# Turning all twelve blocks of probabilities of a head by DMA instead of eight: latent attention on eight cores

## The chip, the cores and the metric

The program runs on all 8 cores of one Trainium2 chip. Each core computes 256 of the 2048 output rows, with the keys and values of its whole sequence; the cores exchange nothing. The metric is the device time of the slowest core in microseconds. Before the change it is 226.9 us, the median of 3 runs (226.68 to 227.49).

## The reference, cut to what matters

Four layers follow one another, each added to the residual: a linear attention, a gated feed-forward layer, an attention with latent keys, and the feed-forward layer again. The change lies in the third, whose core is

```python
scores = jnp.einsum('bhqd,bhkd->bhqk', q, k) * attn_scale
scores = jnp.where(causal[None, None], scores, -jnp.inf)
probs = jax.nn.softmax(scores, axis=-1)
out = jnp.einsum('bhqk,bhkd->bhqd', probs, v)
```

with 16 heads and 1024 keys. The products with the weights of the values and of the output are folded into one matrix ahead of this stage, so a head's product `probs x v` is taken with 64 latent columns.

## The kernel before, in words

Every engine has its own program, written out by hand; engines meet only at semaphores. The order in which an engine's instructions stand in the code is the order in which they run. The four layers are four stages; the third begins some 125 us into the span and ends near 208 us.

A core owns two tiles of 128 queries. The first tile (i = 0) may look at the first 512 keys (4 blocks of 128), the second tile (i = 1) at all 1024 (8 blocks); 12 blocks a head. Per head h:

- TensorE multiplies queries and keys (`scores`, L1646 to L1662), tile 1 first: six products of 512 columns, then three for tile 0. Each product is done three times, with high and low parts of the operands.
- VectorE finds the negated maximum: a reduction over the half of tile 1 that needs no mask (`whole_half`, L1362), the other half with its mask (`masked_half`, L1371), and the first tile with its mask.
- ScalarE takes the exponentials (`exps`, L1525), with the row sums. Tile 1 is exponentiated in place in PSUM, tile 0 into the SBUF tile `probs`.
- The probabilities must be turned before they can be multiplied with the values, and are split in a high and a low part of 16 bits. For tile 1 this is done in rows: ScalarE copies the high part to `rows_hi` (L1544), VectorE subtracts to get `rows_lo` (L1387), and SyncE issues one DMA transpose for each of them (L1245), 8 blocks into `p_hi` and `p_lo`. For tile 0, TensorE turns the four blocks (`turn_probs`, L1675), ScalarE copies the high part out of PSUM (`probs_hi`, L1534) and VectorE subtracts (`probs_lo`, L1379).
- TensorE multiplies with the values (`values`, L1694), three heads later, and VectorE keeps the scaled output (`keep_output`, L1394). `PT = 3` turned buffers make the distance possible; `rows_hi` and `rows_lo` have two buffers each.
- The queries are made two heads ahead (`query`, L1643), copied out by ScalarE (`copy_query`, L1511) and split by GpSimd.

So in VectorE's turn of head h stand: reduction and masked half of h, low rows of h - 1, kept output of h - 3, masked first tile of h, low part of h - 1. The last head is turned wholly by TensorE, because nothing is left to cover a DMA. SyncE's queue holds nothing but these transposes during the stage.

PSUM has 8 banks. Scores of tile 1 use two pairs, scores of tile 0 use one bank (banks[4]), queries another (banks[5]), the turned first tile a third (banks[6]), the output banks[7].

Of the kernel before, what the change touches and what calls it, by code (L numbers as in the profile page):

```python
# [16 lines left out]
F16 = mybir.dt.float16  # L17
ALU = mybir.AluOpType
# [3 lines left out]
P = 128  # L22
# [1111 lines left out]
def latent_attention_and_ffn(L):  # L1134
    nc = L.nc
    with ExitStack() as ctx:
# [26 lines left out]
        probs = L.w_proj.rearrange("p h n -> p (h n)")[:, 0:2 * BLOCKS * P].rearrange("p (h n) -> p h n", h=2)  # L1163
# [4 lines left out]
        rows_hi, rows_lo = (L.o[:, n:n + S].bitcast(F16).rearrange("p (h k) -> p h k", h=2)  # L1168
                            for n in (NOWN * H * RKV, NOWN * H * RKV + S))
# [18 lines left out]
        rows_hi_done, rows_lo_done = sem("rows_hi_done"), sem("rows_lo_done")  # L1188
# [19 lines left out]
        s_b = [[L.banks[4].unsqueeze(1)] * 2, [L.pair[0][:, :, :], L.pair[1][:, :, :]]]  # L1208
        q_b = L.banks[5]
        pt_b = [L.banks[0], L.banks[1], L.banks[6]]  # L1210
        o_b = L.banks[7]
# [6 lines left out]
        minus_one, minus_one_set = sb("minus_one", [P, NOWN]), sem("minus_one_set")  # L1218

        LAST = H - 1  # L1220
        on_pe = lambda h: (GROUPS - 1,) if h < LAST else (0, 1, GROUPS - 1)
        counted = lambda h, g: h + 1 + (on_pe(h).index(g) if h == LAST else 0)
        turns = lambda h: 16 * (h // 2 + 1)

# [12 lines left out]
        def _(sp):  # L1237
            for h in range(LAST):
                at = slice(0, TPB)
# [78 lines left out]
        def _(dve):  # L1318
# [57 lines left out]
            def probs_lo(h, g):  # L1376
                blocks = slice(g * PER, (g + 1) * PER)
                dve.wait_ge(p_hi_done, counted(h, g))
                nc.vector.tensor_tensor(p_lo[:, h % PT, blocks, :], pt_b[g].rearrange("p (k n) -> p k n", n=P),  # L1379
                                        p_hi[:, h % PT, blocks, :], ALU.subtract).then_inc(p_lo_done, 1)  # L1380

            def probs_rows_lo(h):

                dve.wait_ge(rows_hi_done, h + 1)
                if h >= 2:
                    dve.wait_ge(lo_turned[h % 2], turns(h - 2))
                nc.vector.tensor_tensor(rows_lo[:, h % 2, :], s_b[1][h % 2].rearrange("p a n -> p (a n)"),  # L1387
                                        rows_hi[:, h % 2, :], ALU.subtract
                                        ).then_inc(rows_lo_done, 1)
# [48 lines left out]
            for g in on_pe(LAST):  # L1438
                probs_lo(LAST, g)
# [20 lines left out]
        def _(act):  # L1460
# [53 lines left out]
            def exps(h, i):  # L1514
# [3 lines left out]
                if h == 0 and i == 0:  # L1518
                    act.wait_ge(absorbed.c_products, absorbed.NG)
                if h >= 2 and i == 0:  # L1520
                    act.wait_ge(pt_done, h - 1)
                src = s_b[i][h % 2]
                at = slice(first_block[i] * P, (first_block[i] + len(groups_of[i]) * PER) * P)
                dst = src if i == 1 and h < LAST else probs[:, h % 2, at].rearrange("p (a w) -> p a w", w=BANK)
# [4 lines left out]
            def probs_hi(h, g):  # L1529
                blocks = slice(g * PER, (g + 1) * PER)  # L1530
                act.wait_ge(pt_done, counted(h, g))
                if h >= PT:
                    act.wait_ge(pv_done, NOWN * (h - PT + 1))
                nc.scalar.activation(p_hi[:, h % PT, blocks, :], pt_b[g].rearrange("p (k n) -> p k n", n=P), ACT.Copy  # L1534
                                     ).then_inc(p_hi_done, 1)

            def probs_rows_hi(h):

                act.wait_ge(exp_done[1], h + 1)
# [4 lines left out]
                nc.scalar.activation(rows_hi[:, h % 2, :], s_b[1][h % 2].rearrange("p a n -> p (a n)"), ACT.Copy).then_inc(rows_hi_done, 1)  # L1544
# [294 lines left out]
```

## Time and profile before

| | |
|---|---|
| median of 3 runs | 226.9 us |
| the profiled execution | 227.97 us, span 226.2 us on the slowest core |
| spans of the 8 cores | 225.0 to 226.2 us |
| busy share of the span | PE 93%, DVE 69%, ACT 57%, POOL 41% |
| granted TensorE clock in the stage | 1.00 |
| DMA in the stage | 30 transposes, about 124 GB/s |

The shares are means over four stages. In the slices of the page that hold the heads (the 25th to the 34th of 40), VectorE shows 9 tenths throughout, TensorE 9 in all but one, ScalarE 8 to 9, and the DMA engines 4 to 9.

### The profile page before, as it was taken

To read this page: it belongs to the slowest core of one execution; us is meant where nothing else is said; L and a number is where in the kernel's file an instruction comes from. 1 tells how busy PE (TensorE), PEld (TensorE's weight loads), DVE (VectorE), ACT (ScalarE), POOL (GpSimd) and SP (SyncE) were. 2 spreads that over 40 slices of the span, in tenths; PEclk is the share of its full clock that TensorE was granted. 3 is DMA by queue.
4 is the path that set the end of the run, shared out by engine and by line. 5 is a ranking of instruction groups with operands and counts; after the bars stand their busy time and mean duration, and the time that the engine had idled before them with its cause. 6 is when DMAs were issued, how large, how long until landed. Compare 5 with 4: busy or idle time off the path is not lost.

```text
span 226.2 us, 4888 instructions; the slowest of 8 cores (225.0 to 226.2 us)
## 1 busy us (share of the span) xinstructions
PE 210.1 (93%) x1787; PEld 180.8 (80%) x1787; DVE 156.7 (69%) x393; ACT 128.6 (57%) x270; POOL 91.9 (41%) x157
## 2 busy tenths in 40 slices
PE   6769999888999999999999988999999999799994
PEld 6559988686888988887788666888888987699893
DVE  3655321896578365667879679999999999674453
ACT  2532766635534333344375379899899898643351
POOL 4417399443020000900465636775766745102000
PEclk9997999999999999999999999999999999999998
DMA  6979695001993000000000014959969799500001
GB/s 140 271 205 198 122 212 122 2 4 32 313 269 131 0 0 3 0 1 0 4 0 0 3 44 100 135 120 148 91 149 143 83 145 141 116 4 0 3 0 46
DMA packets 54776, 19.80 MB, mean 88 GB/s; under 512 B 44384, under 2 KB 54752, under 8 KB 54752
## 3 DMA queue, kind: packets, MB, share of 16 engines
q1 hardware_dynamic: 54752, 19.49, 44.6%
q8 instruction: 14, 0.23, 0.5%
q14 instruction: 10, 0.08, 0.1%
HBM read 11.36 MB, written 0.26 MB: 51 GB/s over the span
## 4 chain that ended last, share of the span: by engine, by line
DVE 24%; PE 18%; issue 5%; DMA 2%; POOL 1%; ACT 1%; DVEq 0%; POOLq 0%
DVE wide L1387 7%; DVE pair L1371 5%; DVE b_half_min L1362 4%; PE pair L1096 3%; DVE b_p_lo L1379 3%; PE pair L1754 2%; DMA b_p_lo<-wide 2%; PE pair L1611 2%; PE one L759 2%; PE one L1105 2%; PE one L1694 1%; PE pair L772 1%; DVE b_neg_max L1371 1%; DVE wide L1394 1%; PE pair L1600 1%
## 5 line engine op out<-in xcount | busy, mean ns | idle before, releaser
L1660 PE MATMUL pair<-b_kq 128*128 128x512 f32 x144 | 40.3, 405 | 2.2 <-DVE wide L1387 1.8
L1660 PEld LDWEIGHTS pair<-b_kq 128*128 128x128 f32 x144 | 24.7, 189 | 6.7 <-POOL b_kq L1282 1.5
L165 POOL TENSOR_TENSOR ln_var_eps<-ln_mv,eps 128x1 f32<-128x1 f32 (+3 forms) x13 | 2.6, 199 | 57.3 <-DVE ln_mv L158 57.2
L1694 PEld LDWEIGHTS one<-b_v,b_p_hi 128*128 128x128 f16 x384 | 17.4, 98 | 5.3 <-issue 5.3
L1694 PE MATMUL one<-b_v,b_p_hi 128*128 128x64 f16 x384 | 19.1, 193 | 1.4 <-DMA b_p_lo<-wide 1.4
L1525 ACT ACTIVATE pair<-pair,b_neg_max 128x1024 f32<-128x1024 f32 x15 | 16.3, 1088 | 5.8 <-DVE b_neg_max L1371 5.8
L1694 PE MATMUL one<-b_v,b_p_lo 128*128 128x64 f16 x192 | 18.5, 193 | 0.0
L1387 DVE TENSOR_TENSOR wide<-pair,wide 128x1024 f16<-128x1024 f32 x15 | 18.3, 1220 | 0.0
L967 PE MATMUL pair<-f_xt_hi,gu_hi 128*128 128x512 f32 x44 | 17.6, 400 | 0.3 <-ACT f_xt_hi L923 0.3
L930 ACT ACTIVATE f_gate<-pair,gate_s 128x512 f32<-128x512 f32 (+1 forms) x12 | 8.3, 689 | 16.8 <-PE pair L967 16.8
L967 PE MATMUL pair<-f_xt_hi,gu_lo 128*128 128x512 f32 x44 | 17.4, 396 | 0.0
L1694 PEld LDWEIGHTS one<-b_v,b_p_lo 128*128 128x128 f16 x192 | 17.0, 98 | 0.0
L873 DVE SCALAR_TENSOR_TENSOR f_hid<-pair,up_s,f_gate 128x512 f32<-128x512 f32 (+1 forms) x12 | 9.0, 748 | 9.5 <-ACT f_gate L930 9.5
L1544 ACT ACTIVATE wide<-pair 128x1024 f16<-128x1024 f32 x15 | 15.4, 1024 | 0.0
L933 ACT ACTIVATE f_h_hi<-f_hid 128x512 fp32r<-128x512 f32 (+1 forms) x12 | 7.6, 631 | 12.8 <-DVE f_hid L873 12.8
L1371 DVE CUSTOM_DVE_ANT_0 pair<-pair,mask,b_half_min 128x512 f32<-128x512 f32 x16 | 12.1, 759 | 2.7 <-PE pair L1660 0.5
L982 PE MATMUL one<-dn_hi,f_h_hi 128*128 128x256 f32 x48 | 13.5, 287 | 0.1
L967 PE MATMUL pair<-f_xt_lo,gu_hi 128*128 128x512 f32 x44 | 13.5, 395 | 0.0
L1290 POOL TENSOR_TENSOR b_r_sum<-b_row_sum,b_minus_one 128x2 f32<-128x2 f32 x16 | 11.1, 697 | 5.6 <-ACT wide L1525 5.6
L1280 POOL CAST b_kq<-b_q_raw 128x256 fp32r<-128x256 f32 x14 | 5.6, 399 | 19.1 <-ACT b_q_raw L1511 19.1
L982 PE MATMUL one<-dn_lo,f_h_hi 128*128 128x256 f32 x48 | 13.2, 281 | 0.0
L1525 ACT ACTIVATE wide<-pair,b_neg_max 128x512 f32<-128x512 f32 (+1 forms) x17 | 12.1, 711 | 1.0 <-DVE b_neg_max L1371 1.0
(221 smaller groups left out, 625.7 us busy)
## 6 DMA issues: line engine op xcount, KB each, us to landing
wide<-in_w_proj SPq DMA_DIRECT2D x1, 2048.0 KB, 13.7
wide<-in_w_dq_nope_t SPq DMA_DIRECT2D x1, 1536.0 KB, 8.1
x_res<-in_x SPq DMA_DIRECT2D x3, 256.0 KB, 6.6
wide<-in_gate_t SPq DMA_DIRECT2D x2, 320.0 KB, 6.3
wide<-in_up_t SPq DMA_DIRECT2D x2, 320.0 KB, 4.3
wide<-in_down_t SPq DMA_DIRECT2D x1, 640.0 KB, 6.1
w_dk<-in_w_dk_nope_t SPq DMA_DIRECT2D x1, 512.0 KB, 9.6
w_dv<-in_w_dv_t SPq DMA_DIRECT2D x1, 512.0 KB, 11.3
```

Of the source, the lines that this page charges most:

```text
L873: nc.vector.scalar_tensor_tensor(out=hid[rows, t % 2, :], in0=up[rows, :], scalar=L.up_s[rows, t:t + 1], in1=gate[rows, t % 2, :], op0=ALU ...
L930: nc.scalar.activation(gate[to, t % 2, :], g_b[t % 2][rows, :], ACT.Silu, scale=L.gate_s[rows, t:t + 1]).then_inc(gated, 1)
L967: mm = nc.tensor.matmul(dst, wt[:, kk, w], xt[:, kk, chunk(c)], start=(part == 0 and kk == 0 and n == 0), stop=(part == 1 and kk == KD - 1))
L982: mm = nc.tensor.matmul(y_of(i), h[:, t, i * P:(i + 1) * P], w[:, t, :], start=(t == 0 and n == 0 and i % 2 == 0), stop=(t == FT and n == ...
L1290: nc.gpsimd.tensor_tensor(r_sum[:, h % PT, :], row_sum[:, h % PT, :], minus_one[:, :], ALU.pow).then_inc(r_sum_done, 1)
L1362: nc.vector.tensor_reduce(half_min[:, h % 2:h % 2 + 1], s_b[1][h % 2][:, 0, :], AX_X, ALU.min).then_inc(half_min_done, 1)
L1371: nc.vector.tensor_tensor_reduce(out=s, in0=s, in1=L.mask[:, :, :].rearrange("p r n -> p (r n)"), scale=1.0, scalar=half_min[:, h % 2:h % ...
L1387: nc.vector.tensor_tensor(rows_lo[:, h % 2, :], s_b[1][h % 2].rearrange("p a n -> p (a n)"), rows_hi[:, h % 2, :], ALU.subtract).then_inc( ...
L1525: nc.scalar.activation(dst, src, ACT.Exp, scale=-1.0, bias=neg_max[:, h % 2, i:i + 1], accum_out=row_sum[:, h % PT, i:i + 1]).then_inc(exp ...
L1544: nc.scalar.activation(rows_hi[:, h % 2, :], s_b[1][h % 2].rearrange("p a n -> p (a n)"), ACT.Copy).then_inc(rows_hi_done, 1)
L1660: mm = nc.tensor.matmul(s_b[i][h % 2][:, a, :], q[:, h % 2, own], keys[:, a * CH:(a + 1) * CH], start=(n == 0), stop=(n == len(terms) - 1))
L1694: mm = nc.tensor.matmul(dst, pr[:, h % PT, first_block[i] + k, :], v16[:, k, v:v + RKV], start=(k == 0 and n == 0), stop=(k == last and n ...
```

## The change

Heads 0 to 12 turn all 12 blocks by DMA. Both tiles' exponentials stay in PSUM, ScalarE copies the high rows of both (`probs_rows_hi(h, i)`), VectorE subtracts both (`probs_rows_lo(h, i)`), and the two DMA transposes of a head have 12 blocks instead of 8. The bank that held the turned first tile becomes a second buffer for its scores. Heads 13 and 14 still turn the first tile on TensorE, into the query bank (`kept_pt_b`), and head 15 is turned by TensorE as before. The orders on TensorE, VectorE and ScalarE are written anew around it. The rows take 1.5 times the room, and `probs` moves within the same large tile.

```diff
-        s_b = [[L.banks[4].unsqueeze(1)] * 2, [L.pair[0][:, :, :], L.pair[1][:, :, :]]]
+        s_b = [[L.banks[4].unsqueeze(1), L.banks[6].unsqueeze(1)], [L.pair[0][:, :, :], L.pair[1][:, :, :]]]
+        BY_PE = LAST - 2
+        turned_to = lambda h, g: pt_b[g] if h == LAST else kept_pt_b
...
-                    sp.wait_ge(rows_done, h + 1)
-                    sp.dma_start_transpose(turned[:, h % PT, at, :], rows[:, h % 2, :]).then_inc(signal[h % 2], 16)
+                    sp.wait_ge(rows_done[1], h + 1)
+                    if h < BY_PE:
+                        sp.wait_ge(rows_done[0], h + 1)
+                    n = BLOCKS if h < BY_PE else TPB
+                    sp.dma_start_transpose(turned[:, h % PT, 0:n, :], rows[:, h % 2, 0:n * P]).then_inc(signal[h % 2], 16)
...
-            def probs_rows_lo(h):
-
-                dve.wait_ge(rows_hi_done, h + 1)
+            def probs_rows_lo(h, i):
+
+                dve.wait_ge(rows_hi_done[i], h + 1)
                 if h >= 2:
                     dve.wait_ge(lo_turned[h % 2], turns(h - 2))
...
-            whole_half(0)
             latents_lo(TPB - 2)
             latents_lo(TPB - 1)
+            whole_half(0)
...
                 whole_half(h)
                 masked_half(h, 1)
-                probs_rows_lo(h - 1)
+                probs_rows_lo(h - 1, 1)
+                masked_half(h, 0)
+                if h - 1 < BY_PE:
+                    probs_rows_lo(h - 1, 0)
+                else:
+                    probs_lo(h - 1, GROUPS - 1)
                 if h >= 3:
                     keep_output(h - 3)
-                masked_half(h, 0)
-                probs_lo(h - 1, GROUPS - 1)
...
                 for i in (0, 1) if h == 0 else (1, 0):
-                    if h >= 1 and i == 0:
+                    if i == 0 and h > BY_PE:
                         probs_hi(h - 1, GROUPS - 1)
+                    exps(h, i)
+                    if h >= 1 and i == 1 and h < LAST:
                         if h + 2 < H:
                             copy_query(h + 2)
-                    exps(h, i)
+                        probs_rows_hi(h, 1)
...
-                if h >= 1 and i == 0:
-                    pe.wait_ge(exp_done[0], h)
+                if i == 0 and h >= BY_PE + 2:
+                    pe.wait_ge(exp_done[0], h - 1)
                 elif h >= 2:
-                    pe.wait_ge(rows_lo_done, h - 1)
+                    pe.wait_ge(rows_lo_done[i], h - 1)
...
                     scores(h, 1)
-                    if h >= 3:
-                        values(h - 3, 1)
-                        values(h - 3, 0)
-                    turn_probs(h - 1, 0)
+                    if h > BY_PE:
+                        turn_probs(h - 1, 0)
                     scores(h, 0)
                 if h + 2 < H:
                     query(h + 2)
+                if h >= 3:
+                    values(h - 3, 1)
+                    values(h - 3, 0)
```

VectorE in a steady head, from the low rows of the head before to the next reduction. `wide` is the large tile that holds rows and outputs, `pair` and `one` are PSUM banks, `ISA` is the masked minimum and the reading of its result. Before:

```order
L1387 TENSOR_TENSOR wide<-pair,wide 128x1024 [waits b_lo1_turned,b_rows_hi_done]
L1394 TENSOR_TENSOR wide<-one,b_r_sum 128x2x64 [waits b_r_sum_done,b_pv_done]
L1371 ISA pair,b_neg_max<-pair,mask 128x512 [waits b_s0_done]
L1371 ISA b_neg_max 128x1
L1379 TENSOR_TENSOR b_p_lo<-one,b_p_hi 128x512 [waits b_p_hi_done]
L1362 TENSOR_REDUCE b_half_min<-pair 128x1 [waits b_s1_done]
```

And with the change:

```order
L1398 TENSOR_TENSOR wide<-pair,wide 128x1024 [waits b_lo1_turned,b_rows_hi1_done]
L1379 ISA pair,b_neg_max<-pair,mask 128x512 [waits b_s0_done]
L1379 ISA b_neg_max 128x1
L1398 TENSOR_TENSOR wide<-one,wide 128x512 [waits b_lo1_turned,b_rows_hi0_done]
L1404 TENSOR_TENSOR wide<-one,b_r_sum 128x2x64 [waits b_r_sum_done,b_pv_done]
L1370 TENSOR_REDUCE b_half_min<-pair 128x1 [waits b_s1_done]
```

The low part of turned blocks has become a second, shorter subtraction of rows that waits for a transpose, and the kept output has moved behind it.

ScalarE at heads 13 and 14, from the exponential of head 13's second tile (the first row) on. Before:

```order
L1525 ACTIVATE pair,b_row_sum<-pair,b_neg_max 128x1024 [waits b_r_sum_done,b_max1_done]
L1534 ACTIVATE b_p_hi<-one 128x512 [waits b_pv_done,b_pt_done]
L1511 ACTIVATE b_q_raw<-pair,row_scale 128x256 [waits b_q_lo_done,b_q_done]
L1525 ACTIVATE wide,b_row_sum<-pair,b_neg_max 128x512 [waits b_pt_done,b_r_sum_done,b_max0_done]
L1544 ACTIVATE wide<-pair 128x1024 [waits b_hi1_turned,b_exp1_done]
L1525 ACTIVATE pair,b_row_sum<-pair,b_neg_max 128x1024 [waits b_r_sum_done,b_max1_done]
L1534 ACTIVATE b_p_hi<-one 128x512 [waits b_pv_done,b_pt_done]
L1525 ACTIVATE wide,b_row_sum<-pair,b_neg_max 128x512 [waits b_pt_done,b_r_sum_done,b_max0_done]
L1544 ACTIVATE wide<-pair 128x1024 [waits b_hi0_turned,b_exp1_done]
```

And with the change:

```order
L1536 ACTIVATE pair,b_row_sum<-pair,b_neg_max 128x1024 [waits b_r_sum_done,b_max1_done]
L1524 ACTIVATE b_q_raw<-pair,row_scale 128x256 [waits b_q_lo_done,b_q_done]
L1554 ACTIVATE wide<-pair 128x1024 [waits b_hi1_turned,b_exp1_done]
L1536 ACTIVATE wide,b_row_sum<-one,b_neg_max 128x512 [waits b_r_sum_done,b_max0_done]
L1536 ACTIVATE pair,b_row_sum<-pair,b_neg_max 128x1024 [waits b_r_sum_done,b_max1_done]
L1554 ACTIVATE wide<-pair 128x1024 [waits b_hi0_turned,b_exp1_done]
L1544 ACTIVATE b_p_hi<-pair 128x512 [waits b_pv_done,b_pt_done]
L1536 ACTIVATE wide,b_row_sum<-pair,b_neg_max 128x512 [waits b_r_sum_done,b_max0_done]
```

The copy of the turned first tile (`b_p_hi`), which came right after the exponential of the second tile, now stands behind the copy of the long rows; the long rows stand ahead of the first tile's exponential.

VectorE at the opening of the stage: `b_kq` is the low part of the last two key tiles. Before:

```order
L1362 TENSOR_REDUCE b_half_min<-pair 128x1 [waits b_s1_done]
L1350 TENSOR_TENSOR b_kq<-pair,b_kq 128x128 [waits b_k_hi_done] x2
L1371 ISA pair,b_neg_max<-pair,mask 128x512 [waits b_s0_done]
L1371 ISA b_neg_max 128x1
L1371 ISA pair,b_neg_max<-pair,mask,b_half_min 128x512 [waits b_half_min_done,b_s1_done]
```

And with the change:

```order
L1358 TENSOR_TENSOR b_kq<-pair,b_kq 128x128 [waits b_k_hi_done] x2
L1370 TENSOR_REDUCE b_half_min<-pair 128x1 [waits b_s1_done]
L1379 ISA pair,b_neg_max<-pair,mask 128x512 [waits b_s0_done]
L1379 ISA b_neg_max 128x1
L1379 ISA pair,b_neg_max<-pair,mask,b_half_min 128x512 [waits b_half_min_done,b_s1_done]
```

The first reduction has moved behind the keys.

## Rows read from the trace of the kernel before

**Rows 1.** The head of the page.
```profile
span 226.2 us, 4888 instructions; the slowest of 8 cores (225.0 to 226.2 us)
```

**Rows 2.** Busy time by stretch: heads 2, 3, then 4 to 13; POOL, clock, DMA behind.
```profile
137.35:141.36 4.01, 3.53 (x20) 2.66 (x19) 3.85 (x8) 3.64 (x8) 2.87 (x6) 1.00 0.58 131
141.36:145.41 4.05, 4.05 (x55) 3.49 (x54) 3.90 (x10) 3.68 (x8) 2.82 (x6) 1.00 0.88 100
145.41:187.33 41.92, 41.92 (x541) 36.29 (x540) 40.48 (x82) 37.51 (x71) 27.55 (x49) 1.00 0.94 130
```

**Rows 3.** Timeline of VectorE in head 3: start, length in us, engine, line, instruction.
```profile
144.00 0.28 DVE L1394 TENSOR_TENSOR wide<-one,b_r_sum 128x128 f32<-128x128 f32 x1
144.20 0.69 DVE L1371 CUSTOM_DVE_ANT_0 pair<-pair,mask 128x512 f32<-128x512 f32 x1
144.81 0.69 DVE L1379 TENSOR_TENSOR b_p_lo<-one,b_p_hi 128x512 f16<-128x512 f32 x1
```

**Rows 4.** Timeline of VectorE in head 6, a steady one.
```profile
153.78 0.69 DVE L1362 TENSOR_REDUCE b_half_min<-pair 128x1 f32<-128x512 f32 x1
...
155.29 1.22 DVE L1387 TENSOR_TENSOR wide<-pair,wide 128x1024 f16<-128x1024 f32 x1
...
156.43 0.28 DVE L1394 TENSOR_TENSOR wide<-one,b_r_sum 128x128 f32<-128x128 f32 x1
...
156.69 0.70 DVE L1371 CUSTOM_DVE_ANT_0 pair<-pair,mask 128x512 f32<-128x512 f32 x1
...
157.31 0.69 DVE L1379 TENSOR_TENSOR b_p_lo<-one,b_p_hi 128x512 f16<-128x512 f32 x1
```

**Rows 5.** Timeline of TensorE in the same head: four transposes, then scores.
```profile
155.32 0.64 PE L1675 MATMUL one<-ident,wide 128*128 128x128 f32 x4
...
155.71 0.94 PE L1660 MATMUL pair<-b_kq 128*128 128x512 f32 x3
```

**Rows 6.** Timeline of ScalarE in the same head.
```profile
155.47 1.09 ACT L1525 ACTIVATE pair<-pair,b_neg_max 128x1024 f32<-128x1024 f32 x1 [0.32 <-DVE b_neg_max L1371]
...
156.57 0.59 ACT L1534 ACTIVATE b_p_hi<-one 128x512 f16<-128x512 f32 x1
...
158.31 1.02 ACT L1544 ACTIVATE wide<-pair 128x1024 f16<-128x1024 f32 x1
```

**Rows 7.** The tile view of the low transposes: issue in ns (min/median/max), landing in us.
```profile
L1245 SPq DMA_TRANSPOSE b_p_lo<-wide x15: 1231/1262/1973, 136.1 to 194.6; - x15
...
DMA to landing us min/median/max: 2.7/3.0/5.6
```

**Rows 8.** DMA queues from 133.34 to 195.65 us, then from 160 to 164 us: packets, MB.
```profile
q8 instruction: 6, 0.10, 1.0%
q14 instruction: 4, 0.03, 0.3%
...
q8 instruction: 1, 0.02, 3.0%
...
b_p_lo<-wide SPq DMA_TRANSPOSE x1, 5.0
```

**Rows 9.** Timeline of VectorE and TensorE at the opening of the stage.
```profile
126.78 0.68 DVE L1362 TENSOR_REDUCE b_half_min<-pair 128x1 f32<-128x512 f32 x1
127.37 0.54 DVE L1350 TENSOR_TENSOR b_kq<-pair,b_kq 128x128 fp32r<-128x128 f32 x2
...
127.71 0.96 PE L1660 MATMUL pair<-b_kq 128*128 128x512 f32 x3 [0.43 <-DVE b_kq L1350]
```

**Rows 10.** Timeline of the end (VectorE, SyncE, TensorE), and the waits of TensorE.
```profile
192.96 1.22 DVE L1387 TENSOR_TENSOR wide<-pair,wide 128x1024 f16<-128x1024 f32 x1
...
194.64 1.31 SPq L1245 DMA_TRANSPOSE b_p_lo<-wide  x1
...
197.98 0.22 PE L1694 MATMUL one<-b_v,b_p_hi 128*128 128x64 f16 x2
...
PE one L1694 <- DMA b_p_lo<-wide: 1.4, 1, 1.4
```

More of the change, by code:

```diff
@@ L1162, in latent_attention_and_ffn @@
         BLOCKS = TPB + HALF
[L1163 removed]
+        ROWS = BLOCKS * P
+        probs = L.o[:, NOWN * H * RKV + 2 * ROWS:NOWN * H * RKV + 4 * ROWS].rearrange("p (h n) -> p h n", h=2)
         p_hi = sb("p_hi", [P, PT, BLOCKS, P], F16)
@@ L1187, in latent_attention_and_ffn @@
         pt_done, p_hi_done, p_lo_done = sem("pt_done"), sem("p_hi_done"), sem("p_lo_done")
-        rows_hi_done, rows_lo_done = sem("rows_hi_done"), sem("rows_lo_done")
+        rows_hi_done, rows_lo_done = ([sem(f"rows_{n}{i}_done") for i in range(NOWN)] for n in ("hi", "lo"))
         hi_turned, lo_turned = ([sem(f"{n}{i}_turned") for i in range(2)] for n in ("hi", "lo"))
@@ L1218, in latent_attention_and_ffn @@
         minus_one, minus_one_set = sb("minus_one", [P, NOWN]), sem("minus_one_set")
+        columns = lambda i: slice(first_block[i] * P, (first_block[i] + len(groups_of[i]) * PER) * P)
         LAST = H - 1
-        on_pe = lambda h: (GROUPS - 1,) if h < LAST else (0, 1, GROUPS - 1)
-        counted = lambda h, g: h + 1 + (on_pe(h).index(g) if h == LAST else 0)
         turns = lambda h: 16 * (h // 2 + 1)
+        BY_PE = LAST - 2
+        turned_to = lambda h, g: pt_b[g] if h == LAST else kept_pt_b
+        counted = lambda h, g: h - BY_PE + 1 + (g if h == LAST else 0)
         own_ffn = OwnFfn(L, norm, x_added, kq, ctx)
@@ L1431, in _ @@
                 masked_half(h, 1)
-                probs_rows_lo(h - 1)
+                probs_rows_lo(h - 1, 1)
[4 more added lines that the diff above has]
+                    probs_lo(h - 1, GROUPS - 1)
                 if h >= 3:
                     keep_output(h - 3)
-                masked_half(h, 0)
-                probs_lo(h - 1, GROUPS - 1)
             keep_output(H - 3)
-            for g in on_pe(LAST):
+            for g in range(GROUPS):
                 probs_lo(LAST, g)
@@ L1517, in exps @@
                     act.wait_ge(r_sum_done, h - PT + 1)
[L1518 to L1521, printed above, removed]
+                if h >= BY_PE + 2 and i == 0:
+                    act.wait_ge(pt_done, counted(h - 2, GROUPS - 1))
                 src = s_b[i][h % 2]
-                at = slice(first_block[i] * P, (first_block[i] + len(groups_of[i]) * PER) * P)
-                dst = src if i == 1 and h < LAST else probs[:, h % 2, at].rearrange("p (a w) -> p a w", w=BANK)
+                in_place = h < (BY_PE if i == 0 else LAST)
+                dst = src if in_place else probs[:, h % 2, columns(i)].rearrange("p (a w) -> p a w", w=BANK)
                 nc.scalar.activation(dst, src, ACT.Exp,
@@ L1665, in turn_probs @@
                 pe.wait_ge(exp_done[i], h + 1)
[L1666 to L1672 removed]
+                if i == 1:
+                    pe.wait_ge(rows_lo_done[1], LAST)
+                elif h == BY_PE:
+                    pe.wait_ge(q_copied, H - EARLY)
+                elif h < LAST:
+                    pe.wait_ge(p_lo_done, counted(h - 1, GROUPS - 1))
+                for g in groups_of[i]:
                     for n in range(PER):
                         k = g * PER + n
[L1675 removed]
+                        mm = nc.tensor.transpose(turned_to(h, g)[:, n * P:(n + 1) * P], probs[:, h % 2, k * P:(k + 1) * P],
                                                  L.ident[:, :])
@@ L1689, in values @@
                 for k in range(last + 1):
-                    if k % PER == 0 and (i == 0 or h == LAST):
+                    if k % PER == 0 and (h == LAST or i == 0 and h >= BY_PE):
                         pe.wait_ge(p_lo_done, counted(h, groups_of[i][k // PER]))
```

42 lines of the change are left out of this document (19 added, 23 removed).

## The prediction

> **What bounds the kernel now.** Read the page's head first [rows 1], then the busy time by stretch: the reader is to see that heads 4 to 13 take 41.92 us for ten heads, 4.19 us each, that TensorE is busy in all 41.92 of them and VectorE in 40.48, while ScalarE has 37.51 and leaves 0.44 us a head [rows 2]. Two engines are near their limit, so the next view is the timeline, to tell which one sets the 4.19. Head 3 is the key: it has the same instructions, but takes 4.05 us [rows 2]. There VectorE's masked minimum follows the kept output by 0.20 us (144.00 to 144.20) [rows 3], and the low part of the probabilities (144.81) is followed by the next head's reduction at 145.41, 0.60 later [rows 2, 3]. In a steady head the same two steps take 0.26 (156.43 to 156.69) and 0.66 (157.31 to 157.97, which is 153.78 + 4.19) [rows 4]. The two differences, 0.12, are nearly the whole of 4.19 - 4.05 = 0.14. Both instructions wait for scores: TensorE starts the scores of the head's first tile at 155.71 and runs 0.94, to 156.65; VectorE goes on at 156.69 [rows 4, 5]. So VectorE could do a head in 4.05; TensorE, with no gap at all, holds it at 4.19. The four transposes of the first tile stand in that TensorE row: from 155.32 to the scores at 155.71, 0.39 us [rows 5].
>
> **The change, part by part.**
>
> *TensorE, heads 0 to 12.* Four transposes leave: 4.19 - 0.39 = 3.80 us a head. The scores of the first tile get a second buffer, and the products with the values move to the end of the head. Nothing is added. TensorE then waits for VectorE, by 4.05 - 3.80 = 0.25 us a head.
>
> *VectorE.* 512 columns less a copy of themselves are subtracted as before (0.69), now into rows instead of turned blocks: same source type, same output type, same length. The kept output moves behind it; its values are there, since TensorE does them right after the query. Heads 4 to 13 should take 4.05: 10 x 0.14 = 1.4 us saved. Bounds: 0 if something else holds 4.19, and not more than 1.4, because every VectorE instruction stays. I take 1.4, the value of the nearest head. For heads 1 and 2, which keep no output, the floor is 4.05 - 0.20 = 3.85; head 2 takes 4.01 [rows 2], because its low part waits for a copy that comes after the transposes, and head 1 is taken to be like it. Two heads x 0.16 = 0.3 saved.
>
> *ScalarE.* One 512-column copy leaves (0.59 at 156.57 [rows 6]) and one of the same length comes, so its 3.75 us a head stays and is covered by VectorE's 4.05. The order is new: the copy of the long rows (1.02 [rows 6]) goes ahead of the second exponential. That costs nothing while ScalarE has 0.3 us a head to spare, save in head 14 (below).
>
> *Start.* Two low parts of keys now go ahead of the first reduction. Now the reduction begins at 126.78, the low parts at 127.37, and TensorE's scores stand still 0.43 us for the first of them, to 127.71 [rows 9]. Without the reduction in front (a step of 0.59) that wait goes; next late is TensorE's own preceding transpose. The first softmax hangs on these scores: 0.4 saved. Bounds 0 and 0.59.
>
> *End.* Heads 13 and 14 are still turned by TensorE, and their copy on ScalarE now stands behind the copy of the long rows. Behind head 14's reduction: exponential at +1.69 (155.47 - 153.78), 1.10 to the next instruction (156.57 - 155.47), long rows 1.02, copy 0.59, so the copy is ready at 4.40 [rows 4, 6]. VectorE would want it at 1.51 + 1.14 + 0.61 = 3.26 [rows 3, 4]: it waits 1.1 us, and the next reduction comes at 4.40 + 0.60 + 0.20 = 5.20. Queued behind that wait are a kept output, head 15's reduction and its long low rows; these end at 5.20 + 1.51 + 1.22 = 7.93, the last transpose goes out then, and with 3.0 us to landing [rows 7] the products of head 14 start at 10.9. Before, they start at 197.98, 10.65 after head 14's reduction at 187.33 [rows 2, 10]: the last low rows began at 192.96, their DMA at 194.64. So the end costs 0.2, although 1.1 is waited: before, the low DMA left 0.46 late, behind a long issue of the high one (192.96 + 1.22 = 194.18 against 194.64), and TensorE stood still 1.4 us for a landing [rows 10].
>
> *DMA.* Each transpose grows from 8 to 12 blocks. Issue takes 1.26 us now [rows 7]; at half as much again 1.89, twice is 3.8 and fits into 4.05. Not shown before is how soon 12 blocks land. Bounds: 3.0 as now, and 1.5 x 3.0 = 4.5; I take 3.0 + 0.63 = 3.6, only the issue growing, since the landing of two transposes already overlaps. The low one of a head now goes out behind the short rows, at 1.51 + 1.14 + 0.61 + 0.69 = 3.95 after the reduction, and its rows are written again two heads later at 8.10 + 1.51 = 9.61: 5.66 us to land. 3.6 fits. But it can be late: instruction packets travel on the same engines, 6 of 16 KB and 4 of 8 KB in this stage, and in a window with one of them the low transpose took 5.0; the worst took 5.6, against 3.0 [rows 7, 8]. That is 2.0 to 2.6 more, so 5.6 to 6.2: on average 0.2 too late, not at all or 0.6 at the ends. If a quarter of the ten packets meet a low transpose early enough to cost the whole delay, 2.5 x 0.2 = 0.5, which I take. The high transposes have ScalarE's reserve in front of them.
>
> The Trainium skill ("DMA: Bandwidth & Descriptors", section "Anatomy of one DMA") fits a transfer on another path as 2.0 us and bytes over 436 GB/s: by it four blocks more cost 0.3 and not 0.63, 12 blocks land at 3.3, and the 0.5 shrinks to about 0.2. The rows' 3.0 for 8 blocks stands above the 2.6 that the fit gives, so I stay with the rows.
>
> The Trainium skill ("VectorE: DVE Perf Modes", section "The three transpose paths") speaks against the change: 1.3 us for a 128 x 128 block by DMA, 0.39 by TensorE, and it advises TensorE. One after the other, 24 blocks would take 31 us a head. The trace does not bear that out as a rate: 16 blocks a head already pass within 4.19 us, and four TensorE blocks take 0.39 together [rows 5].
>
> **Sum.** -0.4 - 0.3 - 1.4 + 0.2 + 0.5 = -1.4. The profiled execution took 227.97 us (span 226.2 [rows 1] and 1.8 around it); it would take 226.6. The median, 226.9, is 1.1 below that execution; with the same change it is **225.5 us**.
>
> **Rivals.**
>
> *Landings decide (slower).* If 12 blocks land in 4.5 us, the low transposes that meet an instruction packet land at 6.5 or later, 0.85 past the 5.66; with half of the ten packets, five times: 4.2 instead of 0.5. Place: the low rows of every head on VectorE, waiting for the transposes of two heads before. It decides from a landing of 5.66 on. For it: the 5.0 and 5.6 of now, and DMA engines that carry half as much again. Against it: in before only one instruction waits for them, 1.4 us, a product at the end [rows 10]. Result -1.9 + 4.2 = +2.3: 229.2.
>
> *The stage keeps 4.19.* Something that TensorE covers now (a wait from ScalarE's new order, the two extra waits of each subtraction) holds the head. For it: ScalarE has the smallest reserve. Against it: head 3 ran 4.05 with the same load on it. Then 1.4 is not won: -0.5 + 0.5 = 0: 226.9.
>
> *A packet at the end.* The last low transpose has no slack: the products of head 14 wait for it. If an instruction packet meets it, 2.0 to 2.6 come on top. TensorE's instructions are fewer, so packets fall elsewhere than now. Result 225.5 + 2.3 = 227.8.
>
> That the change does not do what it says is excluded: the order shows the transposes gone and 26 DMAs of 12 blocks in place.
>
> **How the numbers follow.** Forecast 0.55, with its own range 224.4 to 226.4 (landings that cost nothing and a start of 0.59, against landings at 6.2); landings 0.18; stage unchanged 0.15; packet at the end 0.12. What a measurement can tell here is about 0.5%, 1.1 us: faster means below 225.8. Of the forecast three quarters lie there (0.41), and a little of the others (0.02): faster 0.43. Landings and half of the packet's case with its dearer end are above 228.0: slower 0.23. Same 0.34. The range leaves out one in ten on either side: from 224.3, where nothing of the 0.5 is lost and the end gains, to 228.8, most of the landings' case.
>
> **What would show it.** Right: VectorE's reductions 4.05 apart in heads 4 to 13, TensorE with gaps of 0.2 to 0.3 us that end by VectorE's long low rows; head 14 about 5.2 long, VectorE idle 1.1 for ScalarE's copy; scores of head 0 0.4 earlier. Wrong: VectorE idle before the low rows for a DMA (landings), reductions still 4.19 apart, an issue longer than 2.0 us, or TensorE standing still over 2 us before head 14's products.

## The result: 0.5% slower, and the profile after

The changed kernel takes 228.9 us (median of 8 runs, 227.93 to 245.8), the kernel before 227.6 us in 8 runs on the same chip. The ratio is 1.0052, 95% interval [1.0031, 1.0073]: slower by half a per cent, where 225.5 us and faster were forecast. Medians include single executions of 240 us and more, at a lower clock, which come with both kernels; ratios leave these out.

The page of the profiled execution (228.5 us), its head and the granted clock in 40 slices, against [rows 1]:

```profile
span 226.8 us, 4784 instructions; the slowest of 8 cores (223.7 to 226.8 us)
...
PEclk9979999999999999999999999999999999699999
```

The 6 in the 35th slice is new: it lies at the end of the stage. Busy time by stretch on the same core, head 3, heads 4 to 13 and head 14, then from the reduction of head 15 to the values of head 13 and from there to the values of head 14 (columns as in [rows 2]: length, busy time of PE, PEld, DVE, ACT, POOL, granted clock, DMA share, GB/s):

```profile
139.74:143.79 4.05, 4.05 (x52) 3.59 (x51) 3.90 (x10) 3.96 (x9) 3.06 (x6) 1.00 1.53 171
143.79:184.93 41.14, 39.74 (x501) 34.50 (x501) 39.14 (x82) 37.69 (x71) 27.53 (x49) 1.00 1.12 194
184.93:190.20 5.27, 4.33 (x51) 2.98 (x51) 4.05 (x10) 4.18 (x9) 1.79 (x3) 1.00 1.01 224
...
190.20:194.55 4.35, 2.40 (x44) 1.99 (x44) 4.12 (x9) 2.48 (x5) 0.70 (x1) 1.00 0.38 86
194.55:198.56 4.01, 4.01 (x48) 4.00 (x49) 0.84 (x2) 0.93 (x2) 0.69 (x1) 0.57 0.19 42
```

Heads 4 to 13 take 41.14 where they took 41.92 [rows 2]; on core 0 it is less:

```profile
142.97:183.41 40.44, 39.61 (x501) 34.48 (x501) 38.99 (x81) 37.52 (x71) 27.52 (x49) 1.00 1.14 193
```

That is 4.04 a head, which was forecast as VectorE's floor (4.05). Over the eight cores the stretch takes 40.44 to 41.18, mean 40.74, against 41.98 before. The steady head of VectorE, against [rows 4], shows the new order and no idle time:

```profile
152.57 0.68 DVE L1370 TENSOR_REDUCE b_half_min<-pair 128x1 f32<-128x512 f32 x1
...
155.81 0.69 DVE L1398 TENSOR_TENSOR wide<-one,wide 128x512 f16<-128x512 f32 x1
156.42 0.28 DVE L1404 TENSOR_TENSOR wide<-one,b_r_sum 128x128 f32<-128x128 f32 x1
156.62 0.68 DVE L1370 TENSOR_REDUCE b_half_min<-pair 128x1 f32<-128x512 f32 x1
```

So in this execution the heads won their time, and the end lost it. The end on VectorE and TensorE, against [rows 10]:

```profile
189.39 0.69 DVE L1387 TENSOR_TENSOR b_p_lo<-pair,b_p_hi 128x512 f16<-128x512 f32 x1 [1.08 <-ACT b_p_hi L1544]
...
191.70 1.22 DVE L1398 TENSOR_TENSOR wide<-pair,wide 128x1024 f16<-128x1024 f32 x1
...
194.21 0.28 DVE L1404 TENSOR_TENSOR wide<-one,b_r_sum 128x128 f32<-128x128 f32 x1
...
194.55 0.23 PE L1708 MATMUL one<-b_v,b_p_hi 128*128 128x64 f16 x2 [1.93 <-DVE wide L1404]
...
196.25 1.95 PE L1689 MATMUL pair<-ident,wide 128*128 128x128 f32 x8
```

The first row is the wait of VectorE that was foreseen. The row at 194.21 keeps the output of head 12; it now stands behind the low part of head 14, and TensorE stands still 1.93 us for it before the values of head 13. Then the clock falls: eight transposes take 1.95, against 1.07 on core 3, which kept its clock:

```profile
196.60 1.07 PE L1689 MATMUL pair<-ident,wide 128*128 128x128 f32 x8
```

Cores 0, 1, 2 and 5 fall to the half level (1.2 of 2.4 GHz, "half clock" below) there, 3, 4, 6 and 7 do not. The values of head 14 come 12.0 us after the reduction of head 14 on the latter and 13.6 on the former, against 10.2 to 10.9 before. The metric is the slowest core, so what half of the cores have, the metric has as a rule.

### The profile page after: what moved, and what is told of

It reads as the page before. It is cut to its first block, busy times and chain, and to the rows that moved or that the text cites. A ratio compares the mean times of both kernels' runs of the same rounds, so it can differ in the third digit from the quotient of the medians.

```text
span 226.8 us, 4784 instructions; the slowest of 8 cores (223.7 to 226.8 us)
## 1 busy us (share of the span) xinstructions
PE 208.2 (92%) x1735; PEld 179.6 (79%) x1735; DVE 155.1 (68%) x393; ACT 129.4 (57%) x270; POOL 91.7 (40%) x157
## 3 DMA queue, kind: packets, MB, share of 16 engines
HBM read 11.36 MB, written 0.26 MB: 51 GB/s over the span
## 4 chain that ended last, share of the span: by engine, by line
PE 21%; DVE 21%; issue 7%; DMA 3%; ACT 1%; DVEq 0%; POOLq 0%; POOL 0%; ACTq 0%; SPq 0%
DVE wide L1398 8%; DVE b_half_min L1370 3%; PE pair L1096 3%; DVE pair L1379 3%; DMA b_p_lo<-wide 3%; PE pair L1769 3%; PE pair L1625 2%; DVE one L1379 2%; PE one L759 2%; PE one L1105 2%; PE one L1708 2%; PE pair L772 1%; DVE b_neg_max L1379 1%; DVE wide L1404 1%; PE pair L1674 1%
## 5 line engine op out<-in xcount | busy, mean ns | idle before, releaser
L1674 PE MATMUL pair<-b_kq 128*128 128x512 f32 x120 | 32.1, 404 | 2.7 <-DVE wide L1398 1.8
L1674 PEld LDWEIGHTS pair<-b_kq 128*128 128x128 f32 x120 | 21.1, 188 | 7.6 <-issue 2.9
L1536 ACT ACTIVATE pair<-pair,b_neg_max 128x1024 f32<-128x1024 f32 (+1 forms) x22 | 21.1, 957 | 4.7 <-DVE b_neg_max L1379 4.6
L1398 DVE TENSOR_TENSOR wide<-pair,wide 128x1024 f16<-128x1024 f32 (+1 forms) x22 | 23.1, 1051 | 0.6 <-DMA b_p_lo<-wide 0.6
L1708 PE MATMUL one<-b_v,b_p_hi 128*128 128x64 f16 x384 | 19.7, 196 | 2.4 <-DVE wide L1404 1.9
L1708 PEld LDWEIGHTS one<-b_v,b_p_hi 128*128 128x128 f16 x384 | 18.0, 99 | 3.7 <-DVE wide L1404 2.0
L1554 ACT ACTIVATE wide<-pair 128x1024 f16<-128x1024 f32 (+1 forms) x22 | 19.4, 889 | 0.5 <-DMA b_p_hi<-wide 0.3
L1708 PE MATMUL one<-b_v,b_p_lo 128*128 128x64 f16 x192 | 19.1, 195 | 0.0
L982 PE MATMUL one<-dn_lo,f_h_hi 128*128 128x256 f32 x48 | 13.2, 280 | 0.0
L151 DVE BATCH_NORM_STATS2 ln_stats<-x_res 128x6 f32<-128x256 f32 x26 | 9.8, 417 | 3.9 <-DMA x_res<-in_x 3.8
```

Source lines behind the costliest of these rows:

```text
L151: L.nc.vector.bn_stats(L.stats[:, slot, :], L.tile(t)).then_inc(norm.stats, 1)
L982: mm = nc.tensor.matmul(y_of(i), h[:, t, i * P:(i + 1) * P], w[:, t, :], start=(t == 0 and n == 0 and i % 2 == 0), stop=(t == FT and n == ...
L1398: nc.vector.tensor_tensor(rows_lo[:, h % 2, at], s_b[i][h % 2].rearrange("p a n -> p (a n)"), rows_hi[:, h % 2, at], ALU.subtract).then_in ...
L1536: nc.scalar.activation(dst, src, ACT.Exp, scale=-1.0, bias=neg_max[:, h % 2, i:i + 1], accum_out=row_sum[:, h % PT, i:i + 1]).then_inc(exp ...
L1554: nc.scalar.activation(rows_hi[:, h % 2, columns(i)], s_b[i][h % 2].rearrange("p a n -> p (a n)"), ACT.Copy).then_inc(rows_hi_done[i], 1)
L1674: mm = nc.tensor.matmul(s_b[i][h % 2][:, a, :], q[:, h % 2, own], keys[:, a * CH:(a + 1) * CH], start=(n == 0), stop=(n == len(terms) - 1))
```

## The experiments

The first theory was just that, called "end" below: the wait for the kept output and the half clock behind it took the gain. The rivals were that the 12-block transposes took it ("landings"), and that the clock falls whatever TensorE waits for ("clock on its own"). Each ratio below is to the kernel before in runs on the same chip.

**One edit on VectorE: the kept output early.**

```diff
                 probs_rows_lo(h - 1, 1)
+                if h == LAST:
+                    keep_output(h - 3)
                 masked_half(h, 0)
...
-                if h >= 3:
+                if 3 <= h < LAST:
                     keep_output(h - 3)
```

> One edit on VectorE: in head 15 the kept output of head 12 goes back ahead of the masked minimum of the first tile. Theory 'end' (TensorE stands still 1.93 us before the values of head 13, because they wait for this kept output, and falls to the half clock of 1.2 GHz afterwards on half of the cores): the wait shrinks to 0.5 to 0.7 us, the values of head 13 start about 1.4 us earlier after the reduction of head 14 (8.2 instead of 9.62), no core shows the granted clock at half level there; the values of head 14 then wait for the landing of the last transposes, at about 11.4 after the reduction instead of 12.03 (full clock) or 13.6 (half clock). Time 227.2 (226.4 to 227.9), 0.75% below the changed kernel. Rival 'landings' (the transposes of 12 blocks took the gain away): the wait at the end is idle time that costs nothing, 228.5 to 229. Rival 'clock on its own' (the half clock does not hang on the wait): the wait goes, the half clock stays, 228.3.

Measured: ratio to before 1.0056 [1.0034, 1.0078], no better than the changed kernel, and above every time that was expected. The wait shrank as foreseen: the values of head 13 come 8.24 us after the reduction of head 14 on seven cores (8.45 on one) instead of 9.62. But the values of head 14 come at 12.4 to 13.2. A new wait stands there, here on core 2, first in the waits of TensorE from 190 to 198 us (total, times, longest):

```profile
PE one L1710 <- DMA b_p_lo<-wide: 1.8, 1, 1.8
```

then in the DMA queues between issue and landing of the last low transposes, 192.59 to 197.06 (packets, MB, share; below, the issue and its us to landing):

```profile
q8 instruction: 1, 0.02, 2.1%
...
b_p_lo<-wide SPq DMA_TRANSPOSE x1, 4.5
```

The last low transposes land after 4.25 to 4.80 us on all eight cores (2.73 to 2.78 in the changed kernel), and one instruction packet of 16 KB lies between issue and landing; such a packet is a piece of the program itself, which the profile lists as queue q8, `instruction`, on the same DMA engines. In the changed kernel the packet comes after the landing. Two cores fall to the half clock behind the longer wait. Theory "end" was right about the wait, but the time that it promised did not come.

**One edit on ScalarE: the turned copy ahead of the long rows in head 14.**

```diff
-                        probs_rows_hi(h, 1)
+                        if h <= BY_PE:
+                            probs_rows_hi(h, 1)
+                if BY_PE < h < LAST:
+                    probs_rows_hi(h, 1)
```

> One edit on ScalarE: in head 14 the copy of head 13's turned first tile and the exponential of the first tile go back ahead of the copy of the long rows. Theory 'end': VectorE's 1.08 us of waiting in head 14 goes, the reductions of heads 14 and 15 are 4.1 to 4.2 apart instead of 5.27, everything behind comes about 1.0 earlier; TensorE's wait for the kept output shrinks from 1.93 to 1.0 to 1.4, since its own work comes less early than VectorE's. Values of head 14 at 10.9 after the reduction without the half clock; if the half clock stays, 12.5. Time 227.3 (226.4 to 228.0). Rival 'landings': 228.5 to 229, the wait moves to the next landing. Rival 'clock on its own': 1.0 less and the half clock as often, 227.9.

Measured: 227.0 us, ratio 0.9948 [0.9929, 0.9967]: within the forecast. Head 14 takes 4.20 to 4.60 instead of 5.27, the values of head 14 come at 10.96 to 11.36, the last low transposes land in 2.73 to 2.77, no core falls to the half clock at the end. TensorE still waits 1.6 to 1.7 for the kept output, where 1.0 to 1.4 was expected; a wait of that length did not bring the half clock on any core. On core 4 (total, times, longest):

```profile
PE one L1711 <- DVE wide L1404: 1.7, 1, 1.7
```

**The order of before in heads 14 and 15 on all three engines** (VectorE's edit in both heads, ScalarE's as above, and the values again ahead of the transposes on TensorE).

> Heads 14 and 15 in the order of before on all three engines (kept output ahead of the masked first tile, turned copy ahead of the long rows, values ahead of the transposes), heads 0 to 13 as changed. Theory 'end': the gain of the start and of heads 1 to 13 (2.3 us in the profile, all cores) stands, and the end costs what it cost before (38.5 to 39.3 from the reduction of head 14). No TensorE wait over 1.5 us, no half clock. Time 225.4 (224.8 to 226.3), about 1% below before. Rival 'landings': what is lost is lost in heads 4 to 13, so at most 0.5 below the changed kernel, 228.4. Rival 'clock on its own': the half clock on half of the cores still costs 1.6, 227.0.

Measured: 1.0092 [1.0064, 1.0120], the slowest of all, 5 us above its forecast. The values now come earlier and wait for landings (TensorE 3.5 us in three waits on the slowest core, up to 2.8). The low transposes of head 11, of 12 blocks, leave 4.0 to 4.4 us after the reduction of head 12, where those of 8 blocks left at 2.8; and the packet lies on the last low transposes on every core (4.24 to 5.49). An order that was good before the change was not good with it.

**Work in TensorE's wait.** Nothing moves, TensorE turns the identity 18 times where it stood still.

```diff
+            pe.wait_ge(exp_done[0], LAST)
+            keep_busy(L, L.banks[4], 18)
             values(H - 3, 1)
```

> Nothing moved: TensorE only does 18 transposes of the identity into a bank that is free (1.7 us of work whose result nobody reads) between the values of head 12 and those of head 13, where it stood still 1.93 us. Theory 'end': the values of head 13 start where they started (9.6 after the reduction of head 14), but no core shows the half clock behind them, so the values of head 14 come at 12.0 on all cores. 1.6 us less on the cores that had it; since other cores are only 0.2 to 1.0 shorter, 0.5 to 1.2 for the slowest: 228.0 (227.4 to 228.5). Rival 'clock on its own': the half clock appears as often, 228.9, or more often, as TensorE does more. Rival 'landings': 228.9.

Measured: 0.9999 [0.9977, 1.0021], 0.5% below the changed kernel. From the reduction of head 15 to the values of head 13, and on to those of head 14, on core 4:

```profile
189.99:194.34 4.35, 4.32 (x62) 3.87 (x62) 4.13 (x9) 2.47 (x5) 0.69 (x1) 1.00 0.38 87
194.34:196.74 2.40, 2.40 (x49) 2.39 (x49) 0.33 (x2) 0.67 (x2) 0.70 (x1) 1.00 0.62 68
```

The first stretch is as long as in the changed kernel (4.35), but TensorE is busy in it; the second takes 2.40 instead of 4.01, at full clock. No core of eight fell to the half level, against four. "Clock on its own" falls: where TensorE worked instead of standing still the half clock did not come, and where it had come it had cost 1.6 us. Not all cores are as quick as core 4: the 18 transposes also bring the packet forward, from 2.8 to 3.8 us behind the issue of the last low transposes to 0.3 to 0.8, so that it falls onto them (landing 3.25 to 4.22), and the values of head 14 come at 12.0 to 13.0.

The same profile shows how far heads 4 to 13 differ from execution to execution. No instruction in them is other than in the changed kernel, and the clock is full, but they take 40.44 to 42.85 us, mean 41.75, where the profile of the changed kernel has 40.74. On core 0, the stretch and VectorE's wait for low transposes in it (total, times, longest); VectorE is also busy 0.6 longer than above (39.58 against 38.99):

```profile
143.02:185.87 42.85, 40.24 (x501) 34.50 (x501) 39.58 (x81) 37.73 (x71) 27.58 (x49) 1.00 1.13 182
DVE wide L1398 <- DMA b_p_lo<-wide: 1.7, 3, 0.8
```

Left was the packet at the end. Does TensorE's own progress call it, and does it slow the transposes that it meets? Five kernels tell.

**Both edits together.**

> Both single edits together: in head 15 VectorE keeps the output of head 12 ahead of the masked first tile, and in head 14 ScalarE copies the turned first tile ahead of the long rows. Theory 'waits' (each wait removed is a gain of its own): TensorE's wait before the values of head 13 falls from 1.1 to under 0.4, the values of head 14 come at 10.0 after the reduction of head 14 instead of 10.8 to 11.0; time 226.2, 0.8 below the kernel with the copy alone. Theory 'packet' (TensorE asks for its next 16 KB of instructions when it has come to a certain instruction, here in the middle of the values of head 13; that packet meets the last low transposes if TensorE gets there before they have landed): the landing of the last low transposes grows from 2.75 to 4.2 to 5.0, the values of head 14 come at 11.2 to 12.0, some cores show the half clock behind the longer wait; time 227.5 to 228.5, not below the kernel with the copy alone (227.0).

Measured: 228.9 us, 1.0031 [1.0009, 1.0052]: of the two edits one had won 1% and the other nothing, and together they lose what the one had won. Theory "packet" holds, and within one execution there are both cases. Core 0 and core 5, from the issue of the last low transposes to their landing:

```profile
q8 instruction: 1, 0.02, 1.9%
b_p_lo<-wide SPq DMA_TRANSPOSE x1, 4.6
```

```profile
q1 hardware_dynamic: 1484, 0.36, 58.7%
b_p_lo<-wide SPq DMA_TRANSPOSE x1, 2.8
```

On core 5 no packet of queue 8 falls into the stretch. Cores 0 to 3 and 7 are like core 0: landing 4.45 to 4.74, values of head 14 at 11.6 to 11.8. Cores 4 to 6 are like core 5: 2.72 to 2.77 and 9.9 to 10.0. No core fell to the half clock there, though some were expected to.

**Both edits, and 80 products of one column on TensorE in heads 1 and 2.** They compute nothing that is read; they move later instructions to other places in the packets.

```diff
+                if h in (1, 2):
+                    pe.wait_ge(absorbed.c_lo_done, absorbed.NG)
+                    for n in range(40):
+                        nc.tensor.matmul(o_b[0:RKV, 0:1], v16[:, 0, 0:RKV], v16[:, 0, 0:1], start=True, stop=True)
```

> The kernel with both edits, and 80 additional tiny products on TensorE (one column each, nobody reads them), 40 at the end of head 1 and 40 at the end of head 2, where TensorE has 1.8 and 0.9 us to spare. They move every later packet of TensorE's instructions by 80 of the some 128 products that one packet holds. Theory 'packet': the packet no longer falls between issue and landing of the last low transposes; these land 2.75 to 2.85 after their issue on all or nearly all cores, the values of head 14 come at 9.9 to 10.2 after the reduction of head 14, no half clock there. Time 226.0 (225.2 to 227.0), about 1% below before. Theory 'waits': the additional products do nothing for the end; same landings and times as with both edits, or 0.3 slower. In heads 4 to 13 the packets fall elsewhere too, which can cost or save up to 1 us by where they meet other transposes.

Measured: 227.0 us, 0.9965 [0.9943, 0.9988]. All eight cores land in 2.72 to 2.82; the values of head 14 come at 9.8 to 10.0 on seven cores and 10.8 on one. With the products, heads 1 to 3 take 0.8 us longer on the four cores that kept the full clock and 2.4 on the four whose clock fell there (12.6 and 14.2 instead of 11.74).

**The same with 70 products, in other places** (26 before the query of head 1, 22 at the end of heads 1 and 2), once with both edits and once with VectorE's edit alone, which had gained nothing.

> As the kernel with both edits and 80 additional products, but 70 of them, and where TensorE waits anyway: 26 ahead of the query in head 1 (it waited 1.0 us there), 22 at the end of head 1 and 22 at the end of head 2 (0.9 us each); 0.034 us a product in the run before. Theory 'packet': last low transposes land 2.7 to 2.9 after their issue, values of head 14 at 9.9 to 10.2 after the reduction of head 14, from there to the end as there (38.0), and heads 1 to 3 take 11.75 again instead of 12.6 to 14.2. Time 226.0 (225.3 to 226.9), 0.9% below before. Rival: the additional products were not the cause, and cores with landings of 4.4 and more come back: 227.5 to 228.9. Rival 'start of the heads': the half clock falls into heads 1 to 3 on some cores as in earlier runs (0.6 to 1.0 us each): 226.8.

> The kernel with VectorE's edit alone (kept output of head 12 early; 230.4 us, slower than the changed kernel) and the same 70 additional products in the gaps of heads 1 and 2. Theory 'packet': the edit lost only because TensorE, 1.8 us earlier, called the packet onto the last low transposes. With the packet moved these land in 2.8 instead of 4.25 to 4.8 us, the values of head 14 come at 10.8 to 11.2 after the reduction of head 14 instead of 12.3 to 13.2, no half clock behind: 227.0 (226.3 to 228.0), at or below before. Rival 'order': the early kept output itself harms (it holds the masked first tile up): 229.5 to 230.4 as without the products.

Measured: both edits 225.9 us, 0.9937 [0.9912, 0.9961]; VectorE's edit alone 226.8 us, 0.9972 [0.9954, 0.9989], where it had 1.0056 without the products. For VectorE's edit on core 2, from issue to landing, no packet of queue 8:

```profile
q1 hardware_dynamic: 1056, 0.26, 42.6%
b_p_lo<-wide SPq DMA_TRANSPOSE x1, 2.7
```

All sixteen cores of the two profiles land in 2.73 to 2.79. With the edit alone the values of head 14 come at 10.9 on every core, with both at 9.8 to 10.0, and the remaining time to the end is 37.8 to 38.1 us on every core, against 38.5 to 39.3 before. The rival "half clock in heads 1 to 3" was right too, on three of eight cores with both edits. Heads 1 to 3 on core 4:

```profile
130.69:134.56 3.87, 3.76 (x58) 3.22 (x58) 3.73 (x8) 3.25 (x7) 2.54 (x5) 0.97 0.45 102
134.56:139.74 5.18, 5.18 (x37) 4.34 (x37) 3.80 (x8) 4.44 (x9) 3.54 (x6) 0.69 0.95 87
139.74:143.80 4.06, 4.06 (x52) 3.59 (x51) 3.91 (x9) 3.34 (x8) 2.47 (x6) 1.00 1.18 269
```

Head 2 takes 5.18 at 0.69 of the clock instead of 3.85. So 1.3 us are still to be had on these cores; how was not tried.

**The products without any edit**, as a control.

> The changed kernel with the 70 additional products in the gaps of heads 1 and 2 and nothing else. Theory 'packet': in the changed kernel the last low transposes land in 2.75 us anyway, because TensorE stands still for the kept output until they have; so moving the packet changes nothing at the end: wait of 1.9 us, values of head 14 at 12.0 (13.6 with the half clock behind the wait) after the reduction of head 14, half clock on some cores, 228.5 to 229.2, 0.4 to 0.6% above before. Rival 'the products help by themselves' (clock, load): 227.5 or less, and a shorter end.

Measured: 229.7 us, 1.0081 [1.0055, 1.0108], a little above what was expected; wait 1.9, values of head 14 at 12.0 to 13.6, four cores at the half clock at the end. By themselves the products do not help.

**Transposes of 8 blocks again**, with the edit on ScalarE. This kernel leaves the first tile's blocks of heads 3 to 12 unturned and multiplies old contents in their place; all other work, waits and orders stay.

```diff
-                    n = BLOCKS if h < BY_PE else TPB
+                    n = BLOCKS if h < PT else TPB
```

> The kernel with the copy edit on ScalarE, in which the transposes from head 3 on carry only the 8 blocks of the second tile; the first tile's blocks of heads 3 to 12 are left unturned (old contents are multiplied in their place), all other work, waits and orders stay. It prices the landing of 12 blocks. Theory 'landings cost the slowest cores': with 12 blocks heads 4 to 13 took 40.45 on the best cores and up to 41.8 on others; with 8 blocks issue falls from 1.42 to 1.25, landing from 3.5 to 2.9, and with an instruction packet to 4.9 to 5.6, which still fits into the 5.66 us that there are: 40.45 on all cores, and the slowest core 0.8 us shorter, 226.2. Theory 'landings fit': the same stretches and 227.0.

Measured: 227.0 us, 0.9955 [0.9934, 0.9977], where 12 blocks gave 0.9948. The landing was shorter, and heads 4 to 13 took 40.72 in the mean of the cores instead of 41.09 (40.44 to 41.25 instead of 40.44 to 41.85), but the time does not show it: the two ratios agree to about 0.3%. So 12 blocks in place of 8 are not what the change loses by. Packets meet transposes of 8 blocks too; what they cost was not measured by itself.

**The start alone**, in the kernel before.

```diff
-            whole_half(0)
             latents_lo(TPB - 2)
             latents_lo(TPB - 1)
+            whole_half(0)
```

> The kernel before with one part of the change alone: at the opening of the stage the two low parts of keys stand ahead of the first reduction. Theory: from the last copy of the latents to the reduction of head 1 it takes 6.3 instead of 6.9 us on every core, as in the changed kernel, and nothing behind it changes: 0.6 us, 227.5 where before has 228.1. Rival: the gain is swallowed by the wait for the query products or for instruction packets that fall elsewhere: 228.1.

Measured: 227.4 us, 0.9972 [0.9953, 0.9991]; 6.28 to 6.30 us from the last copy of the latents to the reduction of head 1 on every core, against 6.88 to 6.90. The gain is real and reaches the end.

## Why the prediction was wrong, step by step

- *Start, 0.4 saved*: 0.6, the upper bound; shown by the kernel with this part alone.
- *Heads 1 and 2, 0.3 saved*: 0.32 on seven cores. On core 3 the half clock fell into head 2 and the three heads took 12.36 instead of 12.06. TensorE waits longer in these heads than before (2.8 us instead of 1.8), and before no core fell there. In the profiles of the first five experiments it was none to four cores. The prediction had no term for it.
- *VectorE, heads 4 to 13, 1.4 saved*: right, 4.04 a head on undisturbed cores.
- *DMA, issue 1.89, landing 3.6, cost 0.5*: the issue took 1.42 in the median, but over 2.0 in 23 of 208 cases, up to 3.4. The low transposes of 12 blocks that met no packet of q8 (56 of 104) landed after 3.56 in the median, as forecast, and those that met one after 4.99, at most 6.0. The cost was 0.3 in the mean of the cores (40.74 against 40.44), and 0.7 on the longest (41.18). In the profiles of the first five experiments, whose heads 4 to 13 carry the same instructions, the mean is 40.92 to 41.75 and the longest core 41.52 to 42.85. So on the longest core the heads lost 0.7 to 2.4 where 0.5 stood; this term was mis-sized for the slowest core, and it changes with the execution. The Trainium skill ("DMA: Bandwidth & Descriptors", section "Anatomy of one DMA") led to an estimate of 3.3, the row's 3.0 and 0.3 for four more blocks: the trace agrees with it for the first transposes (rows below), and in the median of the stage it lies nearer to the 3.6. The 1.3 us a block of the Trainium skill ("VectorE: DVE Perf Modes", section "The three transpose paths") did not come true as a rate: 24 blocks passed in each 4.04 us. Issues of core 0 from 132 to 136.7 us, with their us to landing:

```profile
b_p_hi<-wide SPq DMA_TRANSPOSE x1, 3.3
b_p_lo<-wide SPq DMA_TRANSPOSE x1, 3.3
```

- *End, 0.2 lost: the step that failed.* Its chain was right as far as it went: head 14 took 5.27 (5.20 forecast), the low rows ended 7.99 after the reduction (7.93), the transposes landed at 10.8 (10.9). But the products of head 14 did not start then. The step followed one way to them, through the low rows and the DMA. The other way goes through the values of head 13, which wait for the kept output of head 12, and the change had moved that kept output behind the low part of head 14. The diff shows the move; the prediction named what is queued behind VectorE's 1.1 us and left this instruction out of head 15. The price was 1.2 us for the wait (12.0 against 10.8) and 1.6 for the half clock behind it on half of the cores, in the place of 0.2. Either wait taken away alone brings the products of head 14 back to 10.9 to 11.4, if no packet meets the last low transposes. The second way decided in the kernel before already: there the last low transposes landed at 197.5 (194.64 [rows 10] and 2.9), and the products of head 14 began at 197.89 (the row at 197.98 [rows 10] is already their second block), right behind the transposes that follow the values of head 13:

```profile
196.55 1.07 PE L1675 MATMUL pair<-ident,wide 128*128 128x128 f32 x8
197.45 0.60 PE L1675 MATMUL one<-ident,wide 128*128 128x128 f32 x4
197.89 0.22 PE L1694 MATMUL one<-b_v,b_p_hi 128*128 128x64 f16 x2
```

- *Rivals and signs*: landings did not decide (8 blocks gave the same time to 0.3%), the stage did not keep 4.19. The packet at the end was not in the changed kernel, because TensorE stood still until the transposes had landed; it came as soon as the wait was taken away or filled. Of what was named as showing the forecast wrong, TensorE's standing still over 2 us before head 14's products was 1.93, one head earlier; issues over 2.0 us and VectorE's waiting for a landing (0.4 to 0.6 us in all on three cores) did occur, in that small measure.

The sum of the two profiles: 0.6 + 0.3 + 1.2 won in the mean of the cores, 2.2 lost at the end (41.1 against 38.9 from the reduction of head 14). The mean core is as long as before (99.96 against 99.85 us from the latents on), but the spread between cores has grown from 0.9 to 2.3 us, and the slowest counts. With both edits and the packet moved the kernel is 0.6% faster than before. That is the size of the gain that was forecast, but of another kernel and by other terms: an agreement by luck.

## What to carry to other kernels

When an instruction is moved, look at each consumer of its result, not only at what is queued behind the wait that was noticed: two chains met in the last products, and only one was followed. A wait can cover something, and the gain of its removal is known only when the next thing that comes early is known too. With the slowest of eight cores as metric, an event that half of the cores have is paid by all, so read the profile of every core. And one profile is one execution: heads 4 to 13 took 40.44 on one core and 42.85 on another with the same instructions.

## What the runs showed of the hardware that was not expected

- TensorE's progress calls instruction packets of 16 KB: 70 or 80 more products on TensorE moved them. One that falls between issue and landing of the last low transposes makes these land after 3.3 to 5.5 us instead of 2.75 (24 of 24 cores in three kernels, 5 of 8 in a fourth; none of the 24 with the packet moved). On these 29 cores the packet began 0.3 to 2.45 us after the issue. On one core of the kernel with 8 blocks it began 2.56 after, and the landing took 2.77 as without it. Where it began at 0.3 to 0.8, the issue itself took 1.9 to 2.8 us instead of 1.2. The same was in the kernel before, unnoticed, as a piece of its end in the chain of waits (start, length, what):

```profile
190.09 5.28 DMA b_p_lo<-wide
195.50 1.21 PE one L1694 x36
```

  The 1.4 us that TensorE waited there [rows 10] were those of a transpose of head 13 that a packet had met, as on all eight cores (landing 4.9 to 5.6). How the packet holds the transpose up was not tried.
- 70 products that compute nothing made the kernel with VectorE's edit 0.8% faster (1.0056 to 0.9972), where they moved a packet off a transpose that was waited for. The changed kernel itself they did not help (1.0052 to 1.0081; the intervals overlap). Which code stands where in the stream can weigh as much as its order.
- The half clock at the end came only behind a wait of TensorE: over all the profiles on twelve cores, after waits of 1.89 to 2.71 us. Fourteen other cores waited 1.92 to 2.83 us and kept the full clock, and so did every core with a wait up to 1.84. So standing still is part of the cause, and work in the wait removed it. Why on these cores and not on others stays open.
